# A graph layer and a mixture of experts: results that cross engines a step later, routing for two groups at once, and 100 unused matmuls before the experts

### What is the reference?

```python
# x: 64 x 128 x 128, adj: 64 x 128 x 128 (int32), 8192 tokens in all, 8 experts, hidden width 512
def gnn(x, adj, W_msg, W_upd, bias):
    a = adj.astype(x.dtype)
    h = einsum('bnf,fu->bnu', x, W_msg)
    msg_sum = einsum('bij,biu->bju', a, h)
    deg = sum(a, axis=1)
    messages = where(deg > 0, msg_sum / maximum(deg, 1.0), 0.0)
    return relu(einsum('bnf,fu->bnu', x, W_upd) + messages + bias)

def ffn(x, Wr, br, ln_g, ln_b, W1, b1, W2, b2):
    logits = xt @ Wr + br                      # xt: x as 8192 rows
    top_p, top_idx = top_k(softmax(logits), 2)
    weights = top_p / top_p.sum()
    xe = layernorm(xt) * ln_g[e] + ln_b[e]
    h = gelu(xe @ W1[e] + b1[e])               # exact gelu
    y = h @ W2[e] + b2[e]
    return sum over the two chosen experts of weight * y

x = x + gnn(layernorm(x), adj, ...)
x = x + ffn(layernorm(x), ...)
```

### Which lines change?

- The three powers of -0.5 on POOL are replaced. DVE writes the variances of a group after the merge and of the group three ahead into one tile, ACT takes one square root of all of them at the end of its step, and DVE makes the inverse roots from it at the start of the next step (a reciprocal and one Newton step).
- Group `j - 1` is normalized again and has its logits computed in step `j`, a step later than before, and statistics of the input run three groups ahead. There are 4 slots for input groups (3 before) and 6 for token rows (4 before).
- Routing and places are done for two groups together: routing in step `j` for a pair that begins at group `j - 3`, places for one that begins at `j - 4`. POOL scatters group `j - 4` in step `j`. The exponential of the routing weights is a power of e on POOL.
- Loads of W1 and W2 are issued by SP and no longer by ACT. W1's products on PE are made in two halves of four experts, the search for the largest weight is cut in three, and the float16 halves of the weights are made in steps 4 to 8.
- After the graph part and the tables, ahead of the first transposes of the expert part, PE runs 100 matmuls of 128 columns whose result nothing reads.

The diff, cut to its core:

```diff
 LAG = 2
+WARM = 100
 DEEP = 4
...
+        def batch(j, behind):
+
+            b = (j - behind) // PAIR
+            return b if (j - behind) % PAIR == 0 and 0 <= b < BATCHES else None
+
...
+        def lines(j):
+            return slice(0 if group(j) else 2, 3 if group(j + 3) else 2)
+
+        def steps_before(j, some):
+            return sum(some(i) for i in range(-3, j))
+
+        def has_roots(j):
+            return group(j) or group(j + 3)
 
...
 
+            for n in range(2):
+                load_x(n)
+                load_adj(n)
+            for n in range(2, SLOTS_X):
+                load_x(n)
+            sp.dma_start(w1f[:], W1.rearrange("e d h -> d e h")).then_inc(w1_in, 16)
+            for e in range(2):
+                sp.dma_start(w2f[:, e * 4:(e + 1) * 4], W2[e * 4:(e + 1) * 4].rearrange("e (c p) d -> p e c d", p=P))\
+                    .then_inc(w2_in, 16)
+            for n in range(2, SLOTS_X):
+                load_adj(n)
+            for n in range(SLOTS_X, STEPS):
...
+            def scatter(n):
+                b = n // PAIR
+                pool.wait_ge(pos_ready, b + 1)
+                for g in range(G):
+                    k = n % PAIR * G + g
+                    pool.indirect_dma_start(rows[:, :], bass.IndirectOffsetOnAxis(ap=pos[:, b % 2, k:k + 1], axis=0),
+                                            SR[:, n % SLOTS_SR, g, :], None).then_inc(scattered[n % SLOTS_SR], 16)
...
+            def tokens_of(n):
+                if n >= SLOTS_SR:
+                    landed(pool, n - SLOTS_SR)
+                pool.iota(SR[:, n % SLOTS_SR, :, TOK].bitcast(I32), pattern=[[P, G]], base=n * G * P,
+                          channel_multiplier=1).then_inc(tok_ready, 1)
...
+            def back(n):
+
+                pool.wait_ge(r2_ready, 2 * (n + 1))
+                if n >= 1:
+                    pool.wait_ge(back_ready, 2 * n)
+                pool.tensor_tensor(vr2[:], ve[:, n % 2, 1], r3[:, n % 2, 1], ALU.mult).then_inc(back_ready, 1)
+                pool.wait_ge(back_ready, 2 * n + 1)
+                if n >= 4:
+                    pool.wait_ge(lg_used, 2 * ((n - 4) // PAIR + 1))
+                pool.tensor_tensor(back2[:, n % 4], vr2[:], r3[:, n % 2, 0], ALU.mult).then_inc(back_ready, 1)
 
             def step(j):
                 if group(j):
-                    pool.wait_ge(ve2_ready, 3 * (j + 1))
-                    if j >= 1:
-                        pool.wait_ge(xt_ready, G * j)
-                    pool.tensor_tensor(r2[:, 1], ve2[:, 1], nhalf[:, 0:G], ALU.pow).then_inc(r2_ready, 1)
-                    pool.wait_ge(r2_ready, 5 * j + 1)
-                    pool.tensor_tensor(nm2[:, 1], nm2[:, 0], r2[:, 1], ALU.mult).then_inc(r2_ready, 1)
-                    pool.tensor_tensor(r2[:, 0], ve2[:, 0], nhalf[:, 0:G], ALU.pow).then_inc(r2_ready, 1)
-                    pool.tensor_tensor(vr2[:], ve2[:, 1], r2[:, 1], ALU.mult).then_inc(r2_ready, 1)
-                    pool.wait_ge(r2_ready, 5 * j + 4)
-                    if j >= 2:
-                        pool.wait_ge(lg_used, 2 * (j - 1))
-                    pool.tensor_tensor(back2[:, j % 2], vr2[:], r2[:, 0], ALU.mult).then_inc(r2_ready, 1)
-                if group(j - 2):
-                    scatter(j - 2, range(HG))
-                if group(j + 2) and j + 2 > 0:
-                    deviations(j + 2)
-                if group(j - 2):
-                    scatter(j - 2, range(HG, G))
-                if j == 1:
+                    tokens_of(j)
+                if group(j - 1):
+                    back(j - 1)
+                if j == 2:
                     pool.wait_ge(amax_in, 1)
                     pool.partition_all_reduce(amax_all[:], amax[:], P, RMAX).then_inc(amax_out, 1)
+                if group(j - 4):
+                    scatter(j - 4)
+                b = batch(j, 3)
+                if b is not None:
+                    pool.wait_ge(gap_ready, b + 1)
+                    pool.tensor_tensor(rt[:, 7], euler[:], rt[:, 6], ALU.pow).then_inc(ex_ready, 1)
 
             stage_a(step)
...
+                        nc.scalar.activation(XNT[:, h], bank[h], ACT.Copy).then_inc(xnt_ready, 1)
+                for k in range(4):
+                    if group(m):
+                        keep_upd_and_msg(m, k)
+                    if group(j - 1):
+                        normalize_again(j - 1, 2 * k)
+                        normalize_again(j - 1, 2 * k + 1)
+                if group(j - 1):
+                    act.wait_ge(xt_ready, G * j)
+                    nc.scalar.activation(halves(SR[:, (j - 1) % SLOTS_SR])[0][:, :, 0:P - 1], XT[:, :, 0:P - 1],
+                                         ACT.Copy).then_inc(xhigh_ready, 1)
                 if group(j + 2):
                     n = j + 2
                     act.wait_ge(adj_in[n % 2], 16 * (n // 2 + 1))
                     if n >= 2:
                         act.wait_ge(msg_done, 3 * (n - 1))
                     nc.scalar.activation(AF[:, n % 2], ADJ[:, n % 2], ACT.Copy).then_inc(adj_f32, 1)
...
-                if group(j):
...
-                if group(j - 1):
-                    act.wait_ge(gap_ready, j)
-                    nc.scalar.activation(rt[:, 7], rt[:, 6], ACT.Exp).then_inc(ex_ready, 1)
...
-                if group(j + 2):
                     act.wait_ge(r1_ready, 2 * (n + 1))
                     if n >= 2:
                         act.wait_ge(xnt_done, 2 * (n - 1))
                     for g in range(G):
-                        nc.scalar.activation(XN[:, n % 2, g], X[:, n % 3, g], ACT.Identity, bias=nm1[:, 1, g:g + 1],
-                                             scale=r1[:, g:g + 1]).then_inc(xn_ready, 1)
+                        nc.scalar.activation(XN[:, n % 2, g], X[:, n % SLOTS_X, g], ACT.Identity,
+                                             bias=nm[:, (n + 1) % 2, 0, g:g + 1],
+                                             scale=r3[:, (n + 1) % 2, 2, g:g + 1]).then_inc(xn_ready, 1)
+                if group(j - 1):
+                    for h in range(2):
+                        act.wait_ge(xt_done, 2 * (j - 1) + h + 1)
+                        nc.scalar.activation(XTT[:, h], bank[h], ACT.Copy).then_inc(xtt_ready, 1)
+                if -1 <= j <= 0:
+                    for e in range((j + 1) * 4, (j + 2) * 4):
+                        act.wait_ge(w1_product, e + 1)
+                        nc.scalar.activation(w1f[:, e], bank[(RK, LG)[e % 2]], ACT.Copy).then_inc(w1_kept, 1)
+                if 4 <= j < 4 + C:
+                    c = j - 4
+                    act.wait_ge(scales_ready, 1)
+                    nc.scalar.activation(w1h[c], w1f[:, :, c * P:(c + 1) * P], ACT.Copy, scale=sc[:, 3:4])\
+                        .then_inc(high_ready, 1)
+                    nc.scalar.activation(w2h[c], w2f[:, :, c], ACT.Copy, scale=sc[:, 4:5])\
+                        .then_inc(high_ready, 1)
+                if has_roots(j):
+                    if group(j):
+                        act.wait_ge(ve2_ready, 2 * (j + 1))
+                    if group(j + 3):
+                        act.wait_ge(ve1_ready, j + 4)
+
+                    if group(j - 1):
+                        act.wait_ge(r2_ready, 2 * j)
+                    if group(j + 2):
+                        act.wait_ge(r1_ready, 2 * (j + 3))
+                    nc.scalar.activation(root[:, lines(j)], ve[:, j % 2, lines(j)], ACT.Sqrt).then_inc(root_ready, 1)
             stage_a(step)
 
...
+            def ranks(b):
+                pe.wait_ge(oh_ready, b + 1)
+                if b >= 1:
+                    pe.wait_ge(pos_ready, b)
+                all_of = bank[RK][:, 0:BG * LISTS]
+                mm(all_of, tri[:], oh[:].rearrange("p g n -> p (g n)"), start=True, stop=False)
+                for k in range(1, BG):
+                    mm(all_of[:, k * LISTS:], ones_b[:], oh[:, 0:BG - k].rearrange("p g n -> p (g n)"),
                        start=False, stop=False)
-                mm(bank[7][:, 0:G * LISTS].rearrange("p (g n) -> p g n", g=G), ones_b[:],
-                   carry[:].unsqueeze(1).to_broadcast([P, G, LISTS]), start=False, stop=True).then_inc(rank_done, 1)
+                mm(all_of.rearrange("p (g n) -> p g n", g=BG), ones_b[:],
+                   carry[:].unsqueeze(1).to_broadcast([P, BG, LISTS]), start=False, stop=True).then_inc(rank_done, 1)
...
             def step(j):
-                if j == STEPS + 1:
+                b = batch(j, 4)
+                if b is not None:
+                    ranks(b)
+                if b == BATCHES - 1:
                     totals()
-                if group(j - 2):
-                    ranks(j - 2)
+                if group(j + 1):
+                    messages(j + 1)
+                if j == -2:
+                    small_columns()
+                if -1 <= j <= 0:
+                    w1_products(range((j + 1) * 4, (j + 2) * 4))
                 if group(j - 1):
                     logits(j - 1)
```

(154 more changed lines are left out.)

319 lines of the change are left out of this document (133 added, 186 removed).

### Where does the old version spend its time?

One profiled execution on the slowest core, in us unless ns is written; L12 is line 12 of the kernel. 1 busy time (PEld: TensorE's weight loads), 2 busy tenths in 40 slices (PEclk: granted clock), 3 DMA queues, 4 the chain that ended last, 5 costly groups with the idle time before them and its releaser, 6 DMA issues.

```text
span 483.3 us, 13472 instructions
## 1 busy us (share of the span) xinstructions
PE 362.9 (75%) x4392; PEld 312.0 (65%) x4393; DVE 310.8 (64%) x1062; ACT 271.2 (56%) x376; POOL 262.5 (54%) x292
## 2 busy tenths in 40 slices
PE   0289987648789792410489999999999999999771
PEld 0155265437666662410488989989898989899761
DVE  3726066999498688998166666657666656766621
ACT  1463378466878862410176676666676767677530
POOL 3604004058878877878036555656565666647534
PEclk9999959765885976555599999999999999999987
DMA  9923012035142112263445455545453443444201
GB/s 241 324 59 89 0 35 53 1 98 166 58 143 80 50 51 78 80 217 119 132 117 168 153 167 159 168 151 164 153 149 111 117 132 112 122 121 130 65 23 30
DMA packets 50070, 55.43 MB, mean 115 GB/s; under 512 B 6579, under 2 KB 42837, under 8 KB 50032
## 3 DMA queue, kind: packets, MB, share of 16 engines
q1 hardware_dynamic: 37664, 28.13, 21.9%
q0 software_dynamic: 8608, 21.51, 12.4%
q10 hardware_dynamic: 3760, 5.32, 3.5%
HBM read 31.42 MB, written 24.60 MB: 116 GB/s over the span
## 4 chain that ended last, share of the span: by engine, by line
PE 56%; POOL 12%; ACT 9%; issue 9%; DVE 8%; ACTq 3%; DMA 1%; SPq 0%; POOLq 0%; DVEq 0%
PE zz L744 8%; POOL rows L424 7%; PE zz L746 6%; PE zz L745 6%; PE bank L760 6%; PE bank L762 6%; PE bank L761 6%; PE zz L630 5%; PE bank L718 3%; ACT XN L556 3%; ACT XT L537 3%; ACTq L496 2%; PE bank L610 2%; DVE T L968 2%; PE bank L609 2%
## 5 line engine op out<-in xcount | busy, mean ns | idle before, releaser
L568 ACT ACTIVATE zz<-zz,sc 128x1024 f32<-128x1024 f32 x69 | 75.1, 1088 | 106.6 <-PE zz L746 105.5
L744 PE MATMUL zz<-XN,w1h 128*128 128x128 f16 x552 | 101.1, 223 | 11.2 <-DVE XN L1204 5.7
L457 POOL DMA_INDIRECT rows<-SR x70 | 68.9, 984 | 64.0 <-DVE SR L1199 52.6
L745 PE MATMUL zz<-XN,w1h 128*128 128x128 f16 x552 | 100.8, 222 | 0.0
L746 PE MATMUL zz<-XN,w1l 128*128 128x128 f16 x552 | 100.7, 222 | 0.0
L760 PE MATMUL bank<-w2h,w1f 128*128 x552 | 99.8, 219 | 0.0
L761 PE MATMUL bank<-w2l,w1f 128*128 x552 | 99.7, 219 | 0.0
L762 PE MATMUL bank<-w2h,ADJ 128*128 x552 | 99.7, 219 | 0.0
L1191 DVE SCALAR_TENSOR_TENSOR ADJ<-zz,sc,w1f 128x1024 f16<-128x1024 f32 x69 | 88.1, 1277 | 12.9 <-ACT w1f L574 12.8
L465 POOL DMA_INDIRECT out_rows<-SR x68 | 66.8, 982 | 50.3 <-DVE SR L1199 38.5
L1199 DVE SCALAR_TENSOR_TENSOR SR<-bank,SR 128x128 f32<-128x128 f32 x138 | 42.0, 346 | 72.5 <-PE bank L762 69.3
(11 more groups left out here) (206 smaller groups left out, 670.1 us busy)
## 6 DMA issues: line engine op xcount, KB each, us to landing
SR<-rows SPq DMA_DIRECT2D x138, 132.0 KB, 2.1
X<-in_x SPq DMA_DIRECT2D x8, 512.0 KB, 4.0
ADJ<-in_adj SPq DMA_DIRECT2D x8, 512.0 KB, 5.5
w1f<-in_L_ffn_W ACTq DMA_DIRECT2D x1, 2048.0 KB, 13.0
rows<-SR POOLq DMA_INDIRECT x70, 2.8
out_rows<-SR POOLq DMA_INDIRECT x68, 2.6
rows<-padrow SPq DMA_DIRECT2D x8, 132.0 KB, 2.8
rows<-SR,pos POOLq DMA_INDIRECT x64, 2.4
```

The source lines that it names most:

```text
L457: pool.indirect_dma_start(rows[:, :], bass.IndirectOffsetOnAxis(ap=R[:, q, POSB:POSB + 1].bitcast(I32), axis=0), R[:, q, :], None, bounds_ ...
L568: nc.scalar.activation(zz[u % 2][:], zz[u % 2][:], ACT.Gelu, scale=sc[:, 2:3]).then_inc(g_ready, 1)
L744: mm(z, wh, xt[:, u % DEEP, 2 * k], start=True, stop=False)
L745: mm(z, wh, xt[:, u % DEEP, 2 * k + 1], start=False, stop=False)
```

### How fast was the old version?

| what | value |
|---|---|
| median of 3 runs | 489.56 us (485.23 to 491.42) |
| the profiled execution | 485.12 us |
| its span | 483.3 us |
| PE, DVE, ACT, POOL busy in the span | 362.9, 310.8, 271.2, 262.5 us |
| mean granted clock of PE | 0.871 |

### Faster or slower?

The kernel now needs 13.3% more time.

The changed kernel took 553.42 us (median of 4 runs, 552.91 to 554.74), beside 490.49 us for the kernel before (485.23 to 495.88). The ratio is 1.133, with a 95% interval of 1.123 to 1.142: it is 13% slower. Executions of one kernel scatter by some 2% with the granted clock (the kernel before took 484.83 us at a mean of 0.868 and 496.66 us at 0.846), and each ratio and its interval compare the faster ones alone, so that a ratio can differ a little from the quotient of two medians. The profiled execution took 553.05 us, its span was 551.0 us, the mean granted clock 0.872 (0.871 before). The granted clock is the share of full speed that the page gives for PE, a mean over the stretch named: in this trace the matmuls of the experts start 0.11 us apart where it is 0.50 (243.4 to 246.2 us) and 0.055 us apart where it is 1.00 (246.6 to 250 us).

The account below looks back on a forecast made before the run. No engine was full in the graph part; each waited inside a step for another's result. 29 us less minus 15 more gave near 14, with fewer DVE stalls 18 us: 471 us predicted, range 458 to 484.

Parts of the forecast that it names:

- keeps its instructions, so I leave it alone: Expert part behind the last scatter, to about 252 us later, PE-bound: instructions said to stay, so no change of time forecast.
- fewer stalls of DVE: Graph part, on DVE: a little more gain, taking the forecast saving from near 14 us to 18 us.
- 15 to 16 us a step: Graph part's pipeline of eight groups: each step was to shrink from 17.8 us, about 12 us less over six steps.
- 12 us from the early stall: Early graph part: scaling of the weights holds POOL for 12.7 us; spreading the weight products was to save 12 us.
- some 5 from loads: Early graph part: loads that no longer block ACT were to save some 5 us.
- the drain grows: After the last merge: paired positions and POOL's scatters, one by one, were to make 46 us some 61, returning 15 us.
- about 12 us to the places of the batch before: First term of the drain: about 12 us from the last merge until the previous batch of 16 scatters has its places.
- The unused matmuls ... I count zero: Before the expert part, on PE: about 10 us of matmuls, saving some 2 us or delaying as much; counted zero.
- The strongest rival: Graph part: POOL's scatters and the wide-power wait keep steps at 17 us or more, drain longer; about 488 us, no separate chance.

### Why was the prediction wrong?

**What decided.** The change joins the sixteen float16 tiles of expert weights into one, and every matmul of the experts then reads a slice of that tile at a register address. The compiled loop over eight pairs then has 154 register instructions in PE's stream, which make 863 values, where it had 81 that make 383, and PE stood still for longer: in the expert part it was idle 49.8 us before the first matmul line of the up projection, 11.2 us before the change. With separate tiles again, and the rest of the change as it was, the kernel took 490.81 us in place of 553.42. The kernel before with only the tiles joined took 552.18 us in place of 489.26. The loss is 62.6 us by the first way and 62.9 by the second, and the whole change made 62.9 us (553.42 less 490.49).

**The step that failed: the expert part "keeps its instructions, so I leave it alone".** The forecast put the change of its time, some 252 us from the last scatter to the end, at nothing; it grew by 61.2 us (247.1 to 308.3 us from the landing of the first tile's rows to the end of the span). The matmuls are indeed the same, 552 on each of the six weight lines, at a mean of 219 to 223 ns before and 223 to 224 after. What changed is how their addresses are computed, and this is not counted as busy in any row. A count of the register instructions in PE's stream, in the compiled loop over eight pairs, shows it:

```
values that PE's register instructions make, per loop of 8 pairs (register instructions)
sixteen separate tiles    383   (81)
first layer joined        607   (114)
all joined, or the change 863   (154)
```

The two lines that did it, which the diff as shown leaves out, are `weights = sb("weights", [P, 4, C, E, P], F16)` and the slices `weights[:, k, c]` that replace sixteen tiles of shape `[P, E, P]`. They look like a tidier declaration, and they also give room to `mmat` and `last_of` in the weights' memory. In the forecast no sentence speaks of them.

**How the time is lost.** PE's matmuls start 0.055 to 0.06 us apart where nothing holds them. In the middle of the up projection of a pair of tiles, behind the load of the next pair's expert numbers and amid the addresses of the second layer, one started 0.91 us after the other, where the kernel before took 0.18. Behind that load the compiled loop has nine register instructions that make 54 values, and the kernel before four that make 22. With 69 pairs and 61.2 us lost, the mean is 0.89 us a pair (61.2 / 69). The time from each start to the next, summed by place over the two traces, says where: inside the up projections it went from 100.3 to 146.1 us, 45.8 of the 61.2; between the two runs of 13 matmuls of the down projections, where the first layer's addresses are computed, from 5.2 to 10.9 us; and from a down projection to the transposes behind it, which holds the turns of the loop, from 9.9 to 15.4 us. That the added register instructions hold back the matmuls behind them is the author's reading. The trace agrees as far as it goes: the gap of 0.91 us has no releaser, only the label issue, and it stands where the count has grown.

**The cost is not proportional to the count.** With the first layer's weights alone joined the kernel took 506.20 us, 1.032 times the kernel before (1.017 to 1.046), and its expert part was 16.5 us longer: 27% of the loss for 47% of the extra values. Its 28 extra values a pair (224 / 8) stand between two runs of 13 matmuls and cost some 0.09 us there (5.9 us over the expert part), and another 5.3 us went at the turns of the loop. The second layer's 32 extra values a pair (256 / 8) stand behind the load of the expert numbers, and with both layers joined that place cost 0.66 us a pair (45.8 / 69). What stays open is how much of this is the count of values, and how much the load in front of them; joining the second layer alone was not tried. Nor was it separated whether what they compute or the mere presence of 73 more instructions a loop takes the time. That the joined tile is the cause is shown by taking it out of the one kernel and putting it into the other; that it acts through the added register instructions is read from the place of the gaps and the count.

**The graph part: 18 us less were forecast, and it gave nothing.** With separate weight tiles the changed kernel took 1.005 times the kernel before (0.999 to 1.010). The graph part merges one of eight groups on DVE in each step; the drain is the time from the start of the last merge until the last scatter of rows has landed. The forecast took 29 us off the last merge, put 15 us on the drain, and took off some 4 more for "fewer stalls of DVE", a term for which it names no row.

- *"15 to 16 us a step", "12 us from the early stall and some 5 from loads".* The last merge was forecast near 156 us and came at 166.91, 17.9 us earlier than before in place of 29. The steps gave nothing of this: from the third merge to the eighth the kernel before took 89.5 us (95.33 to 184.84) and the changed one 94.4 (72.48 to 166.91), so a step went from 17.9 to 18.9 us. The early terms gave more than their 17 us: the first two steps went from 60.0 us (35.31 to 95.33) to 35.2 (37.25 to 72.48), 24.8 less, and the first merge came 1.9 later. The hand-over to the next step left a wait between PE and ACT: PE stood 4.18 us until ACT had kept the transposed rows for the logits, because ACT first converted the adjacency and normalized a later group, and then ACT stood 3.86 us for PE. With that block of ACT moved ahead, the last five steps took 86.0 us, against 92.7 to 94.4 in four traces without, and the time was 0.992 of the kernel before (0.987 to 0.997). So the wait was real and worth about 1%. DVE was close to full besides, busy 17.28 of the 20 us from 150 us on (15.99 before); it now makes two float16 halves of the weights, 1.28 us each, in each of the steps 5 to 8. No run took them out again.
- *"the drain grows ... some 61 us".* The mechanism was right and one term too small. The drain was 46.3 us before (184.84 to 231.15) and 70.8 us after (166.91 to 237.74). It gave back 24.5 us, more than the 17.9 us by which the last merge came earlier. Four batches of 16 scatters began at 119.3, 159.9, 187.8 and 215.2 us. From the third to the fourth it was 27.4 us, where the forecast has 27 (20 for the scatters, 7 for power and places), and from the fourth to the last landing 22.5, where it has 22.4. The term that failed is the first, "about 12 us to the places of the batch before": from the last merge to the third batch it was 20.9 us. POOL was still issuing the second batch until 182.2 us, made a power of 2.95 us and then waited for the places.
- The first two batches were late because their places were. In the trace before, the first scatter was issued at 105.7 us, with places made in the step of the third merge (95.33 us). Routing for pairs puts the first places into the step of the fifth merge (109.72 us), and the first scatter came at 119.3; the second places came in the step of the seventh merge (151.35 us), and POOL stood 8.34 us for them before its second batch. So two more steps of lag spent what the early stages had given. An engine with 64 scatters of about 1.27 us each ahead of it, 81 us in all, is helped by an earlier start and by shorter breaks, and not by an earlier last merge.
- Moving POOL's power for the routing weights ahead of the scatters, with separate weight tiles, brought no gain (493.80 us, 1.013, with 1.002 to 1.024): the last gaps closed and POOL waited 9.0 and 4.1 us earlier on, for the routing of the next pair. That POOL sets the end is read from its unbroken work after 179 us in that trace. No run has shortened this end by more than the traces scatter, so it is argued and not shown.
- *"The unused matmuls ... I count zero".* Nothing measured contradicts this, but 2 us either way would not be told from zero. Without them and with separate weight tiles the kernel took 492.84 us, with them 490.81, and the intervals of the ratios overlap (1.004 to 1.021, and 0.999 to 1.010). The clock is where they were meant to help. In the changed kernel's trace they ran from 227.9 to 235.9 us and the clock rose from 0.50 in the first half of them to a mean of 0.91 in the second. PE then stood idle for 5.5 us, and from 241 us on the clock was 0.50 again. With separate weight tiles it went the same way: 1.00 in the stretch in which they ended (232 to 236 us), 0.54 in the next, with 0.16 us of work, and 0.50 from 240 to 244 us.

The strongest rival that the forecast named, that POOL's scatters and power set the step, gave 488 us. That comes close to the 490.81 us of the change with separate weight tiles, in part by luck, since its "17 us or more" a step is not what the traces show: there the steps were set by waits between PE, ACT and DVE, and the end by the late places of POOL's first batches. The graph part was not where the 63 us were.

### What carries over to other kernels?

Where a matmul's operand is picked by a register, each declaration of that operand is part of the inner loop: a slice of a larger tile can cost more address arithmetic than a tile of its own (863 register values a loop against 383 here), and with the joined tile the kernel took 13% longer at an unchanged count of matmuls. Before a change is called harmless for a loop, compare the register instructions that its compiled form has on the engine, and look in the trace for idle time labelled issue between instructions that used to follow each other.

In a pipeline whose last stage is one engine working through a fixed list, count that list from its first item. Here the last merge came 17.9 us earlier and the first scatter 13.6 us later (105.7 to 119.3), and the end did not move forward.

### What was not expected of the hardware?

- One and the same graph part ended at quite different times: the last scatter landed at 231.15 us in the kernel before and at 237.71 us in the one that differed only in the tiles of the weights. All of it arose between the first merge and the second. Between 45 and 65 us, where PE prepared the first layer's weights, its clock was 1.00 and 0.84 (means of 10 us each) in the one and 0.81 and 0.50 in the other. Runs of the kernel before went from 484.83 to 496.86 us, with mean clocks from 0.871 down to 0.843. A difference of 5 us in one trace is no result here.
- A power of 16 columns on POOL took 2.9 to 3.9 us, one of 8 columns 1.6 to 1.7 us: for these two sizes the time goes about with the columns, and one wide power costs what two narrow ones would.
- The unused matmuls ended with the granted clock at 0.91 (mean over their last 4 us), and after 5.5 us without work it stood at 0.50, and without them it stood at 0.50 when the first work came too.
